# Two of four final masks written by ScalarE instead of VectorE

### What does this kernel compute?

```python
dots = jnp.einsum('bhij,hk->bkij', dots, pre_proj)
causal = jnp.triu(jnp.ones((n, j), bool), j - n + 1)
dots = jnp.where(causal, NEG_INF, dots)
topk_vals = jax.lax.top_k(dots, K)[0]
thresh = topk_vals[..., -1:]
dots = jnp.where(dots < thresh, NEG_INF, dots)
attn = jax.nn.softmax(dots, axis=-1)
out = jnp.einsum('bhij,bhjd->bhid', attn, v)
```

### What was edited?

VectorE writes the masks of units 0 and 1 as before. For units 2 and 3 ScalarE writes `F` as Relu(BIG * thr - BIG * score), which is 0 at and above the threshold and very large under it, right in front of the unit's exponential, and waits for it before the exponential overwrites the row. VectorE multiplies the four thresholds by BIG in one small operation, which now also releases `s_lose`.

```diff
+        thrb = sm[:, 0, 0:2 * GU].rearrange("p (a i) -> p a i", a=2)
...
+        s_mask = sem("s_mask")
...
                 act.wait_ge(s_lose, k + 1)
                 row = S[:, k % NS, i, 0:n]
+                if i >= 2:
+                    if k:
+                        act.wait_ge(s_pm, k)
+                        act.wait_ge(s_tfill, turned(k - 1))
+                    act.activation(F[:, i, 0:n], row, ACT.Relu, bias=thrb[:, k % 2, i:i + 1], scale=-BIG_)\
+                        .then_inc(s_mask, 1)
+                    act.wait_ge(s_mask, 2 * k + i - 1)
                 act.activation(row, row, ACT.Exp, bias=negm[:, k % 2, i:i + 1], scale=1.0 / LOW).then_inc(s_prob, 1)
...
                 mark(dve.transpose(doubts[:, 1, :], doubts[:, 0, :]))
                 judged = done[0]
-                mask(k, 2)
                 dve.wait_ge(s_dve, judged)
                 mark(dve.tensor_reduce(flag[:, 0:1], doubts[0:1, 1, :], AX.X, ALU.max))
                 judged = done[0]
-                mask(k, 3)
                 dve.wait_ge(s_dve, judged)
                 doubtful = dve.value_load(flag[0:1, 0:1], min_val=0, max_val=1)
                 with dve.If(doubtful != 0):
                     settle(k)
                 dve.wait_ge(s_dve, done[0])
-                dve.sem_inc(s_lose, 1)
+                dve.tensor_scalar(thrb[:, k % 2, :], thr[:, :], BIG_, None, ALU.mult).then_inc(s_lose, 1)
```

### What does the profiler show before the change?

The page is one execution under the profiler, slowest core; times in us unless marked ns, Lnnn a source line. Parts: engine busy times, 40 slices in busy tenths (PEclk is TensorE's granted clock), DMA queues, the critical chain, the costliest instruction groups (busy, mean ns, idle before and its releaser), DMA issues.

```text
span 2919.2 us, 34402 instructions
## 1 busy us (share of the span) xinstructions
PE 2267.3 (78%) x10182; PEld 1327.0 (45%) x10182; DVE 2416.2 (83%) x9381; ACT 1397.5 (48%) x2143; POOL 5.2 (0%) x43
## 2 busy tenths in 40 slices
PE   6598556677677757778888889888994999874997
PEld 2554333334444424444444445455552555443664
DVE  2505599999999989999999999999998999984445
ACT  1121233344445535556566666666662676762221
POOL 0000000000000000000000000000000000000000
PEclk9699667777888878999999999999997999986998
DMA  2000000000000000000000000000000000001000
GB/s 61 1 1 1 1 1 1 1 1 1 1 1 1 1 0 1 1 1 1 1 1 1 1 1 1 1 1 1 1 1 1 1 1 1 1 1 51 1 1 15
DMA packets 15425, 11.52 MB, mean 4 GB/s; under 512 B 6892, under 2 KB 13686, under 8 KB 15222
## 3 DMA queue, kind: packets, MB, share of 16 engines
q1 hardware_dynamic: 11184, 6.82, 0.9%
q10 hardware_dynamic: 4038, 2.37, 0.3%
HBM read 8.14 MB, written 1.05 MB: 3 GB/s over the span
## 4 chain that ended last, share of the span: by engine, by line
DVE 69%; PE 21%; ACT 4%; issue 4%; DVEq 2%; ACTq 0%
DVE cand L1123 17%; DVE R L1172 10%; DVE r L1174 9%; DVE F L1193 5%; DVE W L1153 5%; DVE W L1152 4%; PE bank L920 4%; PE bank L840 3%; PE bank L928 2%; DVE WP L1187 2%; PE bank L808 2%; ACT R L555 1%; ACT R L548 1%; DVE W L1145 1%; DVE W L1146 1%
## 5 line engine op out<-in xcount | busy, mean ns | idle before, releaser
L808 PE MATMUL bank<-hT,qT 128*128 128x512 f32 (+3 forms) x1280 | 572.6, 585 | 239.7 <-ACT R L521 215.2
L840 PE MATMUL bank<-WP,Y 128*128 128x512 f32 x1088 | 630.7, 665 | 139.2 <-ACT WP L562 137.7
L1123 DVE MAX8 cand<-R 128x8 f32<-128x12 f32 (+15 forms) x4096 | 640.5, 224 | 7.7 <-ACT R L521 7.6
L562 ACT ACTIVATE WP<-bank 128x512 f32<-128x512 f32 x544 | 320.8, 593 | 400.4 <-PE bank L825 396.0
L824 PE MATMUL bank<-ident,R 128*128 128x128 f32 x2176 | 461.0, 294 | 14.7 <-ACT R L555 14.7
L808 PEld LDWEIGHTS bank<-hT,qT 128*128 128x128 f32 x1280 | 239.2, 206 | 489.1 <-ACT R L521 249.1
L825 PE MATMUL bank<-nidentb,F 128*128 128x128 bf16 x2176 | 428.4, 230 | 0.0
L555 ACT ACTIVATE R<-R,negm 128x144 f32<-128x144 f32 (+15 forms) x256 | 309.5, 1211 | 219.4 <-DVEq L1280 219.4
L548 ACT ACTIVATE R<-R,cutb 128x144 f32<-128x144 f32 (+15 forms) x256 | 309.9, 1211 | 210.7 <-DVEq L1165 209.1
L824 PEld LDWEIGHTS bank<-ident,R 128*128 128x128 f32 x2176 | 329.7, 152 | 158.2 <-issue 108.1
L521 ACT ACTIVATE R<-bank 128x1024 f32<-128x1024 f32 (+7 forms) x384 | 290.1, 773 | 166.7 <-PE bank L808 87.8
(11 more groups left out here) (230 smaller groups left out, 2121.4 us busy)
## 6 DMA issues: line engine op xcount, KB each, us to landing
R<-in_L_attn_Wkv ACTq DMA_DIRECT2D x2, 512.0 KB, 8.7
R<-in_L_ffn_gate_w SPq DMA_DIRECT2D x1, 1024.0 KB, 6.5
R<-in_L_ffn_up_w SPq DMA_DIRECT2D x1, 1024.0 KB, 9.4
out<-X SPq DMA_DIRECT2D x1, 1024.0 KB, 5.1
R<-in_L_attn_Wq ACTq DMA_DIRECT2D x1, 512.0 KB, 6.7
WP<-in_L_attn_Wo ACTq DMA_DIRECT2D x1, 512.0 KB, 10.5
R<-in_L_ffn_wi SPq DMA_DIRECT2D x1, 256.0 KB
R<-in_L_ffn_wo SPq DMA_DIRECT2D x1, 256.0 KB
```

What stands on the lines that cost most here:

```text
L808: last = pe.matmul(to, qT[:, k % 2, i, :], hT[:, a:b], start=True, stop=b < n, skip_group_check=True)
L840: pe.matmul(bank[6], Y[:, j, :], PT[:, (blocks_before(k) + j) % 4, :], start=(j == 0), stop=(j == k // 4))\
L1123: mark(dve.max(cand[:, :, c, i], lists(S[:, k % NS, i, 0:n], n, c)))
```

### How long did it take before?

| quantity | before |
|---|---|
| median of 3 runs | 2923.88 us (2918.17 to 2924.88) |
| time of the profiled execution | 2921.19 us |
| its span | 2919.2 us |
| mean granted TensorE clock | 0.88 of full |
| VectorE busy | 2416.2 us (83%) |
| TensorE matmul busy | 2267.3 us (78%) |
| ScalarE busy | 1397.5 us (48%) |
| masks, L1193, VectorE | x256, 197.0 us, mean 771 ns |
| exponentials, L555, ScalarE | x256, 309.5 us, mean 1211 ns |
| counts, L548, ScalarE | x256, 309.9 us, mean 1211 ns |
| candidate lists, L1123, VectorE | x4096, 640.5 us; idle just before them 7.7 us, 7.6 of it for ScalarE's drain L521 |
| transposed drains, L562, ScalarE | x544, 320.8 us |

### What was expected?

VectorE was taken as busy almost all the time, but a loop through three engines as the limit in the widest groups. Terms: 2924 + 45 - 18 + 3 = 2954 us; predicted 2952 us, range 2925 to 2978.

### What happened to the run time?

Change in run time: +0.57%.

The changed kernel took 2938.83 us (median of 4 runs, 2938.20 to 2940.59) against 2923.65 us before (median of 4 runs; the table ahead has the first 3 of them); the ratio is 1.0057, 95% interval 1.0039 to 1.0074. The profiled execution took 2938.94 us with a span of 2937.2 us, 18.0 us more than before. The granted TensorE clock is 0.881 of full in the mean, against 0.88, so the clock explains nothing here.

A forecast was written before the change was run, and what follows sets the result against it.

The forecast's parts named there:

- The widest groups run in a loop with no slack: Sparse attention, width 2064: a 50.1 us loop through three engines has no slack; two masking passes add about 4.1 us a group.
- The term of 30 us for widths 1936 and 2064: Seven or eight attention groups of widths 1936 and 2064 together pay 30 us for ScalarE's masking passes.
- Width 1808 pays 2.7 us a group: Four groups: 3.8 us added against 2.6 us of slack, with accumulating lag, costs about 2.7 us each, 11 us together.
- Width 1680 pays about 4 us: Attention groups of width 1680 together lose about 4 us.
- VectorE saves far less than the 99 us that leave it: Widths 656 to 1552: masks hid the flag's reduction and load, so 0.2 to 0.9 us saved a group, 18 us over 32.
- The narrowest sixteen groups lose 3 us: Narrowest sixteen attention groups: the added bias operation costs about 0.1 us each, with small waits 3 us.
- The strongest rival, a gain: ScalarE's passes fit its cut waits; wide groups stay VectorE-bound, save 1.1 us each: about 2885 us; chance of faster 0.12.

### Why was the prediction right on the direction and large on the size?

Main cause, as shown: the two masking passes that ScalarE now runs in front of exponentials hold up the score drains behind them, and VectorE's next candidate lists wait for those. The passes cost about 40 us, nearly all of it at row widths of 1680 and more and at the end of the attention, while VectorE's relief from two of its masks is worth about 27 us (38 and 31 us by the periods inside the traces). With ScalarE's passes cut to 16 columns the kernel took 2891.59 us, with VectorE's masks kept beside ScalarE's 2958.79 us, and before 2918.16 us on the same chip. With the change kept out of the 20 widest of 64 groups it took 2899.04 us there. The change as a whole was measured at 2938.83 us against 2923.65 us.

The prediction said 2952 us, 28 us slower; measured were 15.2 us by the medians and 18.0 us between the two profiles. Point by point:

- *The widest groups run in a loop with no slack, and pay 4.1 us each.* The mechanism held: at width 2064 the period from cut to cut went from 49.6 to 53.7 us, and the stretch from first exponential to last drain from 11.9 to 15.9 us. The size 4.1 us holds for two periods there; the four at 1936 rose by 2.8 to 3.9 us. The term of 30 us for widths 1936 and 2064 measured 28.2 us (13.9 + 7.0 + 7.3). The last two groups pay in another way than the prediction says: the next tile's drains are gone, and the exponentials of a group, 7.7 us, become 11.8 us on a bare path.
- *Width 1808 pays 2.7 us a group, 11 us for four.* This term was mis-sized: 5.8 us. The slack between ScalarE's last drain and VectorE's lists was read in the first group alone, 2.6 us, and a lag that builds up was put on top for all four. In the kernel before that slack was 2.60, 0.94 and 0.03 us in the first three groups. The passes lengthened the way to the last drain by 3.67 us in the first two, and the three periods rose by 1.1, 2.8 and 2.9 us, which is that lengthening less the slack. So 2.7 us a group came near for two of them without the reason given. The fourth period fell by 1.0 us. It holds the rare exact settlement of doubtful rows on VectorE, 87.7 us in the kernel before, in which ScalarE and TensorE catch up: with both engines writing the masks it changed by less than 0.1 us.
- *Width 1680 pays about 4 us.* Measured 3.8 us, what is left of the passes' cost after VectorE's relief: with the passes cut to 16 columns these four groups gained 3.9 us.
- *VectorE saves far less than the 99 us that leave it, since the flag's reduction and load were hidden under the masks; 18 us over widths 656 to 1552.* The mechanism held, and the total measured 18.0 us (20.2 us up to width 1424 and 0.8 at 1552, less 2.9 below 656). That the totals agree is in part luck: forecast were 0.2 us a group at 656 and 0.9 us at 1552, and measured were 0.5 and 0.2 us. The groups up to 1424 gained more than forecast, and at 1552 ScalarE's passes already took back 3.2 of the 4.0 us that VectorE's relief gives there alone. At width 656 there are 0.88 us behind the flag's reduction without work where the fourth mask used to run, and over all groups VectorE's idle time at this place rose from 33.2 to 66.5 us.
- *The narrowest sixteen groups lose 3 us with the added bias operation.* This step failed in its sign: they gained 2.9 us. The operation went in where VectorE had waited on the flag in any case, and with VectorE's masks kept beside the new operation these periods were 0.05 us shorter than before, not longer. From the flag's reduction to the next group's first operation it is 1.14 us after (795.12 to 796.26) and was 1.15 us before (798.09 to 799.24) at width 656.
- *The strongest rival, a gain: ScalarE fits the passes into its waits for the cut, which gives 2885 us.* It does so in the narrow groups, where both engines writing the masks cost nothing. In the wide ones it cannot: the passes come ahead of the drains that VectorE's next lists need, and only behind them does ScalarE wait for the cut.

So 28 us forecast and 18 us in the profiles differ by 6 us in the narrowest groups, 5 us at width 1808, 2 us above it, and 1 us the other way up to the first cut; the rest is that the forecast stands 2 us under its own sum of 2954 us, without a reason given. Another 3 us lie between the profiles and the medians.

The loop through drains and lists may not be the only one. When ScalarE drained the last unit's scores ahead of the fourth mask, the list waits from 1700 us on went from 54.0 to 32.1 us but the kernel stayed at 2932.15 us, 14.0 us slower than before, and ScalarE's waits for the cut fell from 27.2 to 1.6 us. So in that kernel ScalarE's own order, with its waits for TensorE, sets the pace of the groups of 1808 and wider. How much of this the moved drains added stays open: their waits for TensorE's fills grew from 12.8 to 29.0 us. That a second loop of nearly the same length stands in the changed kernel itself is therefore argued and not shown. What speaks for it is that ScalarE waits there for the cut 0 to 2.2 us a group at 1936 and 2064, less than the 4 us that its passes add.

The Trainium skill, "Perfetto Trace Analysis", section "Optimizing Scalar/DVE Operations", says that with VectorE saturated, moving some work to ScalarE may make sense. In this case it did for rows up to 1424 wide, where VectorE was busy 525.2 of 560 us in the kernel before (790 to 1350 us): with the change there alone the kernel was 19.1 us faster. It did not for the widest rows, where VectorE was just as busy by its share (153.2 of 160 us from 2380 to 2540 us) and yet not alone in setting the pace.

### What carries over to other kernels?

A busy share of 48% on the receiving engine is no room by itself. Ask what the receiving engine does next and who waits for it: here the passes stood ahead of drains that the relieved engine needed at once. Work out the length of each loop at the smallest and at the largest tile; when the limit changes over on the way, make the change only on its good side, which here turned +15 into -19 us. Read the slack in every group of a width and not in the first alone: here it went from 2.60 to 0.03 us within one width. And before counting a removed instruction in full, look for a latency that it hid.

### What did the runs show of the hardware that was not expected?

- A mask on ScalarE takes 2.00 to 2.02 us at 2064 columns and 0.84 us at 656, as its exponentials do, so 0.83 us per thousand columns (1.17 us over 1408 columns); on VectorE the same masks took 1.27 and 0.54 us. The Trainium skill, "ScalarE: Activation LUTs", section "Step-by-step: what each stage is for", states one element a cycle and lane whatever the function, measured at 0.833 ns an element; the trace agrees.
- A write by ScalarE that its next instruction waits for through a semaphore cost little: the exponential starts 2.04 to 2.05 us after the start of a 2.00 to 2.02 us mask. Without such a wait the next instruction starts 1.92 to 1.93 us after the start of a 2.02 us exponential (2493.51 to 2495.44, 2497.95 to 2499.87).
- The time up to the first cut of the attention varied from 342.0 to 352.0 us between profiled executions, with only a small fill of zeros added there in one of the kernels. It is larger than several of the effects studied, and only periods read inside the trace are free of it.
